# The last stage of a two-layer graph kernel in rounds of two chunks, x1 joined three chunks ahead

### What does this kernel compute?

```python
def _layernorm(x, axis=-1, eps=1e-05):
    m = jnp.mean(x, axis=axis, keepdims=True)
    v = jnp.var(x, axis=axis, keepdims=True)
    return (x - m) / jnp.sqrt(v + eps)

def _L1_gnn_ref(features, A, W1, b1, g1, be1, W2, b2, g2, be2):
    ...
    h = jax.nn.relu(_batchnorm(x @ W1.T + b1, g1, be1))
    out = h @ W2.T + b2
    out = _batchnorm(out, g2, be2)
    return out.reshape(b, n, -1)
x = _layernorm(x + _L0_gnn_ref(x, adj, ...), axis=-1)          # x1
x = _layernorm(x + _L1_gnn_ref(x, adj, ...), axis=-1)          # the last stage
```

### Which lines change?

The third pass goes over rounds: chunks 0, 1, 14 and 15 alone, and chunks 2 to 13 in six pairs. In a pair's round VectorE takes the statistics of the first chunk, then the reciprocal (one instruction for both chunks) and its batch of the round before, then the statistics of the second chunk, then the eight aggregations. ScalarE takes one root for both chunks of a round, in the middle of its four batches of the second chunk of the round before. GpSimd makes the shift of a round in two instructions for both chunks. x1 is put into the banks three chunks ahead, not four, and the transposes of TensorE carry `is_transpose=True`, with which the first pass transposes already (L924). The statistics, roots and shifts of the ring lie side by side in one tile each.

```diff
--- before.py
+++ after.py
@@ -188,9 +188,12 @@
         hh = [gnn2_more.tile(f"hh{k}", [128, HALVES, COLS]) for k in range(SLOTS)]
         agg2 = [hh[k][:, 0, :] for k in range(SLOTS)]
         st = [whole.tile(f"st{k}", [128, NB, 6]) for k in range(RING)]
-        mean_var = [whole.tile(f"mean_var{k}", [128, NB, 2]) for k in range(RING)]
-        neg_mean, root, rstd, shift_row = (
-            [whole.tile(f"{n}{k}", [128, NB, 1]) for k in range(RING)] for n in ("neg_mean", "root", "rstd", "shift_row"))
+        mean_vars = whole.tile("mean_vars", [128, RING * NB, 2])
+        neg_means, roots, rstds, shift_rows = (
+            whole.tile(n, [128, RING * NB, 1]) for n in ("neg_means", "roots", "rstds", "shift_rows"))
+        mean_var, neg_mean, root, rstd, shift_row = (
+            [whole_ring[:, k * NB:(k + 1) * NB, :] for k in range(RING)]
+            for whole_ring in (mean_vars, neg_means, roots, rstds, shift_rows))
         mean = [mean_var[k][:, :, 0:1] for k in range(RING)]
         eps, warm = whole.tile("eps", [128, 1]), whole.tile("warm", [128, 1])
         minus_half = whole.tile("minus_half", [128, NB])
@@ -697,13 +700,13 @@
 
 
         TURN, LN, LN_END, AGG2, HIDDEN, STATS = 0, 1, 2, 3, 5, 7
-        MIX, START, END_DVE, END_ACT = range(4)
+        ROUNDS = [(0,), (1,)] + [(c, c + 1) for c in range(SLOTS, CHUNKS - SLOTS, SLOTS)] + [(CHUNKS - 2,), (CHUNKS - 1,)]
         POOL1 = slice(3, NB)
         BY_ACT = range(0, 3)
         SCALED_BY_DVE = 2
         hT_bank, agg2_bank, o_bank = bank[4:6], bank[6:8], bank[4:6]
         hid_bank = [bank[0:2], bank[2:4]]
-        AHEAD = 4
+        AHEAD = 3
         TAIL = CHUNKS - 2
         SECOND_BANK = {TAIL: 0, TAIL + 1: 1}
         MAIN = NB // 2
@@ -770,8 +773,30 @@
             here = o_all[:, columns(c)]
             engine.tensor_scalar(here, here, scale[:, 2, :], shift[:, 2, :], ALU.mult, ALU.add).then_inc(counter, 1)
 
-        def ln_by_act(act, n, k, rows_of, target_of, batches):
-            act.wait_ge(shift_out, n + 1)
+        def slots_of(r):
+
+            return slice(ROUNDS[r][0] % RING * NB, (ROUNDS[r][-1] % RING + 1) * NB)
+
+        def round_root(act, r):
+            act.wait_ge(var_out, CHUNKS + ROUNDS[r][-1] + 1)
+            here = slots_of(r)
+            nc.scalar.activation(roots[:, here, 0], mean_vars[:, here, 1], ACT.Sqrt, bias=eps[:, 0:1]).then_inc(root_out, 1)
+
+        def round_rstd(dve, r):
+            here = slots_of(r)
+            dve.wait_ge(root_out, CHUNKS - EARLY + r + 1)
+            nc.vector.reciprocal(rstds[:, here, 0], roots[:, here, 0]).then_inc(rstd_out, 1)
+
+        def round_shift(pool, r):
+            here = slots_of(r)
+            pool.wait_ge(var_out, CHUNKS + ROUNDS[r][-1] + 1)
+            nc.gpsimd.tensor_scalar(neg_means[:, here, 0], mean_vars[:, here, 0], -1.0, None, ALU.mult).then_inc(neg_out, 1)
+            pool.wait_ge(neg_out, CHUNKS + r + 1)
+            pool.wait_ge(rstd_out, CHUNKS - EARLY + r + 1)
+            nc.gpsimd.tensor_tensor(shift_rows[:, here, 0], neg_means[:, here, 0], rstds[:, here, 0], ALU.mult).then_inc(shift_out, 1)
+
+        def ln_by_act(act, shifts, k, rows_of, target_of, batches):
+            act.wait_ge(shift_out, shifts)
             for b in batches:
                 last = nc.scalar.activation(target_of(b), rows_of(b), ACT.Identity, bias=shift_row[k][:, b, :],
                                             scale=rstd[k][:, b, :])
@@ -871,14 +896,14 @@
                 nc.gpsimd.tensor_tensor(x1_lo[:, here, :], x1[:, here, :], x1_hi[:, here, :].bitcast(F32),
                                         ALU.subtract).then_inc(x1_lo_out, 1)
 
-            def third_pass(j):
-                if j + SCALED_BY_DVE == CHUNKS - 1:
-                    pool.wait_ge(o_out, CHUNKS)
-                if j + SCALED_BY_DVE < CHUNKS:
-                    scale_outputs(nc.gpsimd, j + SCALED_BY_DVE, scaled_by_pool)
-                c = at_chunk(j, END_DVE)
-                if c is not None:
-                    ln_shift(pool, CHUNKS + c, c % RING)
+            def third_pass(r):
+                for n, c in enumerate(ROUNDS[r]):
+                    if c + SCALED_BY_DVE == CHUNKS - 1:
+                        pool.wait_ge(o_out, CHUNKS)
+                    if c + SCALED_BY_DVE < CHUNKS:
+                        scale_outputs(nc.gpsimd, c + SCALED_BY_DVE, scaled_by_pool)
+                    if n == 0 and r > 0:
+                        round_shift(pool, r - 1)
 
             for c in range(EARLY):
                 sum_of_halves(c)
@@ -899,8 +924,9 @@
             for c in range(SPLIT_FIRST, CHUNKS):
                 split_kept(c)
             pool.wait_ge(bn2_done, 1)
-            for j in range(CHUNKS + END_DVE):
-                third_pass(j)
+            for r in range(len(ROUNDS)):
+                third_pass(r)
+            round_shift(pool, len(ROUNDS) - 1)
 
         def pe_gnn2(pe):
             pe.wait_ge(small_in, 32)
@@ -965,6 +991,7 @@
                     pe.wait_ge(scaled_by_pool, c + 1 - SCALED_BY_DVE)
                 for b in range(NB):
                     last = nc.tensor.matmul(mix_rows(c)(b), o_all[:, c * COLS + b * T:c * COLS + (b + 1) * T], ident[:, :],
+                                            is_transpose=True,
                                             start=False, stop=b == NB - 1 or (c >= TAIL and b == MAIN - 1))
                 last.then_inc(mix_made, 1)
 
@@ -994,7 +1021,7 @@
 
         def act_ln_end(act, c):
             k = c % RING
-            ln_by_act(act, c, k, lambda b: res[k][:, b, :], lambda b: x1[:, c * NB + b, :], BY_ACT)
+            ln_by_act(act, c + 1, k, lambda b: res[k][:, b, :], lambda b: x1[:, c * NB + b, :], BY_ACT)
 
         def act_aggregated(act, c):
             k = c % SLOTS
@@ -1035,23 +1062,33 @@
                     nc.scalar.activation(hh[k][:, h, :], hid[h][:, columns(c)],
                                          ACT.Relu, bias=shift[:, h, :], scale=scale[:, h, :]).then_inc(hh_out, 1)
 
-            def third_pass(j):
-                c = at_chunk(j, END_ACT)
-                if c is not None:
-                    ring = c % RING
-                    if c >= TAIL:
-                        need(act, stored[ring], 16 * (c // RING))
-                    elif end_by_act(c) < NB:
-                        act.wait_ge(part_b, CHUNKS + parts_by_dve(c))
-                    else:
-                        need(act, stored[ring], 16 * (c // RING))
-                    ln_by_act(act, CHUNKS + c, ring, mix_rows(c), lambda b: normed[ring][:, b, :], range(end_by_act(c)))
-                    if c == CHUNKS - 1:
-                        act.wait_ge(part_a, CHUNKS + c + 1)
-                        act.dma_start(out_v[:, c * NB:c * NB + MAIN, :], normed[ring][:, 0:MAIN, :]).then_inc(stored[ring], 16)
-                c = at_chunk(j, START)
-                if c is not None:
-                    ln_root(act, CHUNKS + c, c % RING)
+            def normalise(r, c, root_inside=None):
+
+                ring = c % RING
+                if c >= TAIL or end_by_act(c) == NB:
+                    need(act, stored[ring], 16 * (c // RING))
+                else:
+                    act.wait_ge(part_b, CHUNKS + parts_by_dve(c))
+                act.wait_ge(shift_out, CHUNKS + r + 1)
+                for b in range(end_by_act(c)):
+                    if b == MAIN and root_inside is not None:
+                        round_root(act, root_inside)
+                    last = nc.scalar.activation(normed[ring][:, b, :], mix_rows(c)(b), ACT.Identity, bias=shift_row[ring][:, b, :],
+                                                scale=rstd[ring][:, b, :])
+                last.then_inc(part_a, 1)
+                if c == CHUNKS - 1:
+                    act.wait_ge(part_a, CHUNKS + c + 1)
+                    act.dma_start(out_v[:, c * NB:c * NB + MAIN, :], normed[ring][:, 0:MAIN, :]).then_inc(stored[ring], 16)
+
+            def third_pass(r):
+                done = ROUNDS[r - 1] if r > 0 else ()
+                alone = len(ROUNDS[r]) == 1 and len(done) < SLOTS
+                if alone:
+                    round_root(act, r)
+                for n, c in enumerate(done):
+                    normalise(r - 1, c, r if n == SLOTS - 1 else None)
+                if len(done) == 1 and not alone:
+                    round_root(act, r)
 
             for j in range(EARLY, CHUNKS + HIDDEN):
                 first_pass(j)
@@ -1068,8 +1105,9 @@
             act.wait_ge(last_o_seen, 1)
             nc.scalar.activation(o_all[:, columns(CHUNKS - 1)], o_bank[(CHUNKS - 1) % SLOTS][:, :],
                                  ACT.Identity, bias=cols[:, ROW_B2:ROW_B2 + 1]).then_inc(o_out, 1)
-            for j in range(CHUNKS + END_ACT):
-                third_pass(j)
+            for r in range(len(ROUNDS)):
+                third_pass(r)
+            normalise(len(ROUNDS) - 1, CHUNKS - 1)
 
         def dve_residual(dve, c, turned):
             k = c % RING
```

(48 more changed lines are left out.)

### Where does the old version spend its time?

One profiled execution on the slowest core, in us unless ns is written; L12 is line 12 of the kernel. 1 busy time (PEld: TensorE's weight loads), 2 busy tenths in 40 slices (PEclk: granted clock), 3 DMA queues, 4 the chain that ended last, 5 costly groups with the idle time before them and its releaser, 6 DMA issues.

```text
span 426.0 us, 6052 instructions
## 1 busy us (share of the span) xinstructions
PE 408.9 (96%) x2005; PEld 321.8 (76%) x2005; DVE 346.0 (81%) x782; ACT 301.0 (71%) x560; POOL 118.9 (28%) x202
## 2 busy tenths in 40 slices
PE   8999999998999999999999999999988999999992
PEld 7788888876778889999997788777865665344892
DVE  2559988899879779688787666999996999688896
ACT  3466777667768666685866555864779999787497
POOL 1635400000000000000000000133675775698572
PEclk9999999999999999999999999999999999999997
DMA  6323210000100000000000000001101320000045
GB/s 195 127 81 101 75 51 0 2 0 2 49 1 2 0 2 0 0 2 1 2 0 0 2 0 2 1 10 39 52 25 52 99 75 1 0 1 2 25 177 196
DMA packets 9038, 15.41 MB, mean 36 GB/s; under 512 B 1200, under 2 KB 2608, under 8 KB 9008
## 3 DMA queue, kind: packets, MB, share of 16 engines
q1 hardware_dynamic: 7488, 12.48, 9.1%
q0 software_dynamic: 656, 2.10, 1.4%
q10 hardware_dynamic: 864, 0.46, 0.4%
HBM read 10.83 MB, written 4.19 MB: 35 GB/s over the span
## 4 chain that ended last, share of the span: by engine, by line
PE 73%; DVE 12%; ACT 8%; issue 4%; POOL 1%; DMA 1%; POOLq 0%; DVEq 0%
PE bank L551 8%; PE bank L553 8%; PE bank L552 8%; PE bank L943 7%; PE bank L563 5%; PE bank L565 5%; PE bank L564 5%; PE bank L917 4%; PE bank L352 3%; PE bank L347 3%; PE bank L361 3%; PE bank L341 3%; ACT normed L776 3%; ACT gate L607 2%; PE bank L935 2%
## 5 line engine op out<-in xcount | busy, mean ns | idle before, releaser
L607 ACT ACTIVATE gate<-bank,gate_bias 128x512 f32<-128x512 f32 (+1 forms) x182 | 114.6, 668 | 49.9 <-PE bank L565 49.8
L853 POOL TENSOR_TENSOR h_sum<-H_hi,H_lo 128x512 f32<-128x512 f32 x16 | 21.6, 1354 | 234.2 <-DVE H_lo L669 226.9
L551 PE MATMUL bank<-H_hi,w_hi 128*128 128x512 f32 (+1 forms) x182 | 71.1, 391 | 3.1 <-ACT p_gate L380 1.4
L553 PE MATMUL bank<-H_hi,w_lo 128*128 128x512 f32 (+1 forms) x182 | 70.5, 388 | 0.0
L552 PE MATMUL bank<-H_lo,w_hi 128*128 128x512 f32 (+1 forms) x182 | 70.5, 387 | 0.0
L637 DVE TENSOR_TENSOR cell_in<-gate,gate 128x512 f32<-128x512 f32 (+1 forms) x32 | 21.5, 672 | 34.9 <-ACT gate L607 34.9
L563 PE MATMUL bank<-state_hi,w_hi 128*128 128x512 f32 (+1 forms) x128 | 49.1, 384 | 0.1
L565 PE MATMUL bank<-state_hi,w_lo 128*128 128x512 f32 (+1 forms) x128 | 48.8, 381 | 0.0
L564 PE MATMUL bank<-state_lo,w_hi 128*128 128x512 f32 (+1 forms) x128 | 48.7, 381 | 0.0
L613 ACT ACTIVATE cell_tanh<-cell 128x512 f32<-128x512 f32 (+1 forms) x50 | 30.5, 610 | 20.5 <-DVE cell L647 17.7
L551 PEld LDWEIGHTS bank<-H_hi,w_hi 128*128 128x128 f32 x182 | 34.2, 188 | 10.8 <-ACT p_gate L380 1.9
(11 more groups left out here) (125 smaller groups left out, 878.4 us busy)
## 6 DMA issues: line engine op xcount, KB each, us to landing
xr<-in_x_dram SPq DMA_DIRECT2D x16, 256.0 KB, 2.7
xs<-in_x_dram SPq DMA_DIRECT2D x15, 256.0 KB, 2.7
out_dram<-normed SPq DMA_DIRECT2D x15, 256.0 KB, 2.0
w_nat<-in_Wih_dram POOLq DMA_DIRECT2D x4, 256.0 KB, 3.1
w_nat<-in_Whh_dram POOLq DMA_DIRECT2D x3, 256.0 KB, 3.1
xs<-in_x_dram ACTq DMA_DIRECT2D x4, 64.0 KB, 2.8
w1T<-in_W_dram POOLq DMA_DIRECT2D x1, 128.0 KB, 2.7
w2T<-in_W_dram POOLq DMA_DIRECT2D x1, 128.0 KB, 3.0
```

Of the source, the lines that this page charges most:

```text
L551: nc.tensor.matmul(ps, w_hi[p - 1][0][:, g, :], in_hi, start=True, stop=False)
L553: last = nc.tensor.matmul(ps, w_lo[p - 1][0][:, g, :], in_hi, start=False, stop=step == 0)
L607: nc.scalar.activation(gate[x][g][:, 0:n], gate_bank_of(x, g)[:, 0:n], FUNCS[g], bias=gate_bias[:, j:j + 1]).then_inc(gates_out[x], 1)
```

### How fast was the old version?

| | |
|---|---|
| time, median of 3 runs (lowest to highest) | 428.51 us (427.75 to 428.82) |
| the profiled execution: its time; span of its trace | 428.17 us; 426.0 us |
| busy share of the span, PE / VectorE (DVE) / ScalarE (ACT) / GpSimd (POOL) | 96% / 81% / 71% / 28% |
| chain of waits that ended last, whole span: PE / DVE / ACT / DMA | 73% / 12% / 8% / 1% |
| the same from 393 us to the end: ACT normalising (L776) / ACT root (L746) / DVE statistics (L734) | 34.6% / 6.7% / 7.5% |
| last stage: first ACT batch begins; last ACT batch ends | 401.79 us; 423.45 us |
| transposes of the last stage (L967), records of PE | 128 for 64 transposes, 16.5 us |
| granted TensorE clock, mean of the span; the last of 40 slices | 0.995; 7 tenths, PE busy 2 tenths |

### What did the forecast say?

Only the last stage's 25 us could move, with VectorE setting the pace at 2.70 us a pair; -0.5 - 0.4 + 0.6 + 0.3 - 0.2 = -0.2 us gave 428.2 us, between 426.9 and 429.5.

### Did it help?

The edit hardly moved the run time (+0.18%).

The changed kernel took 429.03 us in the median of 20 runs (427.92 to 430.71), the kernel before 428.47 us (427.33 to 428.92). The ratio is 1.0018, 95% interval 1.0010 to 1.0026: slower by little more than half a microsecond, where the forecast was no measurable change with a gain of 0.2 us.

The account below looks back on a forecast made before the run.

Parts of the forecast that it names:

- earlier start by the transposes marked `is_transpose`: Start of last stage: one record per transpose, not two, brings first statistics, waiting 0.68 us for TensorE, 0.4 us forward.
- wait for the first pair: Start of last stage: rounds of two make ScalarE wait about 0.6 us for the first pair's reciprocal.
- pairs, with the store wait that may shrink: Six pairs at VectorE's 2.70 us against ScalarE's 2.78 gain 0.5 us; VectorE's half-microsecond store wait may shrink by 0.2.
- the end: VectorE waits for chunk 14's root behind six ScalarE batches; that wait, 0.38 us before, grows by about 0.3 us.
- The clock: Last stage: TensorE's gaps drop its clock to 1.2 GHz, 1.7 us a chunk, kernel near 432.5 us; slower had chance 0.16.

### Why was the prediction wrong?

The main cause of the slower time is the order at the end of the stage. With the new order VectorE finishes chunk 14 before it aggregates chunk 15, and waits 1.04 us for chunk 14's root, which ScalarE takes only in the middle of chunk 13; ScalarE then waits 0.67 us for chunk 15's aggregation. From ScalarE's start on chunk 12 to the end of its last batch this is 5.15 us, against 4.43 us before (419.59 to 424.74, and 419.02 to 423.45 us). With nothing but the aggregation of chunk 15 moved in front of the finishing of chunk 14, this stretch took 4.42 us and the kernel 428.18 us. That is a ratio to before of 0.9994 (0.9983 to 1.0005), against 1.0018 for the change, and 1.0010 for the change with TensorE's clock held by added products.

Point by point, from VectorE's first scaling on, in us:

| term | forecast | measured |
|---|---|---|
| earlier start by the transposes marked `is_transpose` | -0.4 | -0.63 at ScalarE's first batch |
| wait for the first pair | +0.6 | +0.47 |
| pairs, with the store wait that may shrink | -0.5 - 0.2 | -0.07 at full clock |
| the end | +0.3 | +0.74 at full clock |
| sum | -0.2 | +0.51 at full clock, +0.81 with the clock fallen |

The measured values at full clock are those of the run in which TensorE was kept busy at the end with products of zero; there ScalarE's batches begin 4.42 us after the scaling, chunk 2 follows at 7.87 us, chunk 12 at 22.05 us, and the last batch ends at 27.22 us. The start and the first pair came out 0.36 us better than forecast and hid a third of the 1.07 us by which the pairs and the end came out worse; that they did is luck. (The forecast's sum of -0.2 us, taken from 428.51 us, gives 428.3 us and not the 428.2 us that it names.)

**The earlier start** was right in kind and too small. Plain products in place of the marked transposes put the first statistics 0.50 us later again (1.80 against 1.30 us after the scaling) and the time at 429.83 us, where the kernel before took 428.36 us. In the whole stage they cost 0.91 us (28.13 against 27.22 us, the clock held in both), so the marked transposes hid much of what the new order lost. The Trainium skill, in "Perfetto Trace Analysis", section "Transposes", says to use the transpose and not a standard matmul; the runs agree, by those 0.50 us at the start and 0.91 us in the stage.

**The pairs** are the step that failed first. The prediction took VectorE's own instructions as the pace, 2.70 us a pair. That estimate was nearly right for VectorE alone: with ScalarE's root moved one batch earlier, VectorE waited for no other engine in the rounds and a pair took 2.73 us. But in the change the pace is a circle of two engines, 2.83 us long. One round of the changed kernel, from its chain of waits, goes around it ("issue" is time in which no wait shows; the chain cuts overlaps, so that the root, started at 415.29 us, stands there from 415.42 us on):

```profile
412.81 0.21 DVE rstds L788
...
413.12 0.42 DVE normed L1195
413.54 0.03 issue
413.56 0.03 ACT normed L1076
413.59 0.33 issue
413.92 1.50 ACT normed L1076 x4
415.42 0.19 ACT roots L783
```

VectorE's batch starts 0.31 us after its reciprocal; 0.44 us later, as VectorE's batch has ended, ScalarE's first batch of the same chunk starts; after five batches, 1.73 us, comes the root at 415.29 us, and 0.35 us later the next reciprocal at 415.64 us. Together that is 2.83 us. In the rounds before this one the chain stays on VectorE, as its statistics end at almost the same time as the root (409.97 and 409.95 us, with the reciprocal at 409.98 us); that the root is what the reciprocal waits for is shown by the earlier root, with which it came 0.77 us after the start of the statistics and not 0.86 us. That kernel was executed once. ScalarE waits for VectorE's batch, since the code lets one of the two at a time read a chunk's bank. The old order had the same wait, but VectorE's batch had ended about 0.4 us before ScalarE came to the chunk (409.88 and 410.32 us), so the wait never showed. The Trainium skill, in "PSUM — Partial Sum Buffer", section "PSUM bank collisions raise a hardware error", says why the wait is there: two engines may not access one bank at a time on the same partitions. No run here shows such a collision, all kernels keep the engines apart. Saving six roots (0.19 us each) on ScalarE was worth nothing in a circle in which ScalarE waits for VectorE once in each round. The store wait of 0.53 us did go; it had held ScalarE's start on chunk 12 back by 0.35 us, and the five rounds up to there, each 0.05 us longer than the 2.78 us before, ate most of that.

**The end** was seen but mis-sized. The prediction named the wait for chunk 14's root and put the loss at 0.3 us. It took the 0.38 us that VectorE waits before the change as the wait for that root. But that wait, at 422.02 us, is for chunk 15's root; for chunk 14's VectorE did not wait at all:

```profile
420.54 0.16 DVE L750 RECIPROCAL rstd<-root 128x4 f32<-128x4 f32 x1
```

So the whole 1.04 us is new. Chunk 14's root stands behind five batches of ScalarE, three of chunk 12 and two of chunk 13, where the prediction counted six. And it did not follow the wait one step on: what VectorE finishes late is also what stands in front of chunk 15's aggregation, and so ScalarE waits a second time.

**The clock** was named as the way to a slower time, at 432.5 us, as a fall in the whole stage. In the two traces of the change it stayed at 2.4 GHz until 416 us, though TensorE waited in every round, and then fell to 1.2 GHz for the last two chunks: near 416.0 us in the first, inside a wait of 1.08 us for ScalarE (to 416.36 us), and near 416.7 us in the second, just after the same wait (to 416.55 us). Such a wait alone does not make it fall: with chunk 15's aggregation moved, and with the root one batch earlier, TensorE waited the same 0.64 and 1.08 us, and the clock held to its last transpose. Where it fell, the last eight transposes took 1.91 us, and VectorE waited 0.34 us. Ten of the first 20 executions have the lower mean clock and spans near 427.2 us, the other ten 426.2 us; with TensorE kept busy at the end no execution had it, and the kernel took 428.72 us against 429.19 us for the change on the same chip, with intervals of the two ratios that overlap. So the clock adds 0.3 us to the stage where it falls (27.52 and 27.49 us against 27.22 us) and is the smaller part of the loss. The Trainium skill, in "TensorE: Matmul & The Clock Gate", section "Part 4: PE-mode transpose", says that transposes do not count as TensorE's work for the clock in the way products do. The six executions with plain products have mean clocks of 0.993 to 0.996, which agrees; but plain products also fill the time, so the runs do not tell the kind of work from its amount. And with x1's products between them the marked transposes ran at 2.4 GHz from 397 to 416 us.

Open: the groups of executions lie 1.0 us apart in span, and the traces explain 0.3 us of it inside the stage. In the two traces with the fallen clock the stage also began later, at 397.22 and 397.38 us against 396.67 to 396.92 us in the four other traces with marked transposes, ahead of all that the change touches; why is not known. No trace of the unmodified change at the higher clock was taken. With only chunk 15's aggregation moved, one execution of eleven had the low clock, though TensorE's wait of 1.08 us is the same there; why it falls so seldom was not tried. The change from four to three chunks ahead was not tried by itself; with marked transposes and the clock held no trace shows VectorE's statistics waiting for TensorE in the rounds, so no cost of it shows.

### What carries over to other kernels?

Work saved on the busiest engine is a gain only if no wait closes a circle through it: follow one item from an engine to the others and back to the same instruction of the next round, and compare that length with each engine's own sum. When steps are put together in pairs, look at the first and the last round by themselves, and follow each wait to the next one behind it: here 1.04 us on one engine made 0.67 us on the other. Moving one step (a root by one batch, 0.87 us of the stage; an aggregation in front of a wait, 0.79 us) was worth more than the pairs themselves, 0.07 us.

### What did the runs show of the hardware?

The mean granted clock of one and the same kernel is not the same from execution to execution: 0.987 to 0.994 for the change, where the kernel before stands at 0.994 to 0.998 on the same chip. With half of its transposing gone and a wait in every round, TensorE still had 2.4 GHz from 397 to 416 us; the clock then fell in two traces around the end of a wait of 1.08 us, and in two others with the same wait it held to TensorE's last work. And on VectorE a batch that needs the 128x8 reciprocal in front of it starts 0.29 to 0.31 us after it, or 0.24 us in the first pair's round (404.39 to 404.63 us), while an instruction that doesn't depend on it starts 0.07 us (402.10 to 402.17 us) to 0.12 us (400.96 to 401.08 us before the change) after a 128x4 one.
